# A decoder layer's cross attention: rotary scores as two products per head over stacked query parts

**Trace summary.** How to read it: one execution, slowest core, us unless ns; L and a number is a source line. 1 busy time by engine, 2 the same in 40 slices (tenths; PEclk the granted TensorE clock), 3 DMA queues, 4 the chain that set the end, 5 groups by cost and what they waited for, 6 DMA issues and landing times. The chain is left out here.

```text
span 2146.4 us, 34006 instructions
## 1 busy us (share of the span) xinstructions
PE 1954.3 (91%) x11470; PEld 1645.5 (77%) x11470; DVE 1424.7 (66%) x3420; ACT 1006.0 (47%) x2390; POOL 571.2 (27%) x510
## 2 busy tenths in 40 slices
PE   4999999999999999979995699999999999936886
PEld 3999999999999999858884477777777777724664
DVE  6566666666666666566654567676667676664885
ACT  3454545454545454453333344444444444454763
POOL 0232323232323232200000133333333333202432
PEclk9999999999999999879997699999999999977998
DMA  4101010101010101034421200000000000020000
GB/s 178 50 21 50 20 49 20 49 20 49 20 49 20 49 20 59 20 128 158 149 89 41 81 23 20 2 20 22 2 20 2 22 20 0 1 98 1 21 25 35
DMA packets 33412, 92.25 MB, mean 43 GB/s; under 512 B 3024, under 2 KB 4688, under 8 KB 31568
## 3 DMA queue, kind: packets, MB, share of 16 engines
q1 hardware_dynamic: 33360, 91.58, 11.8%
HBM read 66.41 MB, written 25.17 MB: 43 GB/s over the span
## 5 line engine op out<-in xcount | busy, mean ns | idle before, releaser
L1307 POOL TENSOR_TENSOR head_raw<-head_raw,x_rr 128x512 f32<-128x512 f32 x128 | 133.4, 1042 | 307.5 <-DVE x_rr L1390 307.5
L1340 ACT ACTIVATE head_raw<-head_raw,x_nb 128x256 f32<-128x256 f32 x256 | 128.5, 503 | 96.1 <-DVE x_nb L1410 96.1
L48 PE MATMUL a_bank<-a_wv_hi,xT_hi 128*128 128x256 f32 x512 | 144.5, 282 | 0.0
L49 PE MATMUL a_bank<-a_wv_lo,xT_hi 128*128 128x256 f32 x512 | 142.8, 279 | 0.0
L50 PE MATMUL a_bank<-a_wv_hi,xT_lo 128*128 128x256 f32 x512 | 142.7, 279 | 0.0
L365 POOL TENSOR_TENSOR a_prob<-a_prob,a_rr 128x512 f32<-128x512 f32 x64 | 67.3, 1073 | 259.1 <-DVE a_rr L573 259.1
L1405 DVE CUSTOM_DVE_ANT_0 head_raw<-x_s,t_mask 128x256 f32<-128x256 f32 x256 | 98.5, 422 | 51.2 <-PE x_s L50 44.7
L452 ACT ACTIVATE a_e<-a_bank 128x256 f32<-128x256 f32 x128 | 49.2, 384 | 176.3 <-PE a_bank L50 173.1
L472 ACT ACTIVATE a_prob<-a_prob,a_nb 128x128 f32<-128x128 f32 x256 | 99.3, 391 | 68.9 <-DVE a_nb L566 68.9
L535 DVE TENSOR_TENSOR a_kT_lo<-a_bank,a_kT_hi 128x512 fp32r<-128x512 f32 x64 | 44.3, 692 | 128.9 <-ACT a_kT_hi L454 128.9
L454 ACT ACTIVATE a_v_hi<-a_bank 128x512 fp32r<-128x512 f32 x64 | 38.3, 598 | 174.1 <-PE a_bank L50 174.1
(11 more groups left out here) (327 smaller groups left out, 6710.0 us busy)
## 6 DMA issues: line engine op xcount, KB each, us to landing
attT<-a_att SPq DMA_DIRECT2D x32, 512.0 KB, 2.6
head_raw<-attT SPq DMA_DIRECT2D x16, 1024.0 KB, 6.8
head_raw<-in_xw SPq DMA_DIRECT2D x8, 1024.0 KB, 4.8
X<-in_x SPq DMA_DIRECT2D x4, 1024.0 KB, 8.5
raw_q<-in_wq SPq DMA_DIRECT2D x8, 512.0 KB, 3.7
raw_k<-in_wk SPq DMA_DIRECT2D x8, 512.0 KB, 4.5
raw_v<-in_wv SPq DMA_DIRECT2D x8, 512.0 KB, 5.4
X<-in_wo SPq DMA_DIRECT2D x1, 4096.0 KB, 13.6
```

The source lines that it names most:

```text
L48: pe.matmul(out, lh, rh, start=first, stop=False)
L49: pe.matmul(out, lh, rl, start=False, stop=False)
L1307: pool.tensor_tensor(prob[:, t], prob[:, t], rr[:, t, :].unsqueeze(2).to_broadcast([P, 2, KEYS]), ALU.mult).then_inc(p_ready, 1)
L1340: ins = act.activation(prob[:, t, h, :], prob[:, t, h, :], ACT.Exp, bias=nb[:, t, h:h + 1], scale=X_SCALE, accum_out=rs[:, t, h:h + 1])
```

**Starting point.**

| what | before |
|---|---|
| time, median of 3 runs | 2147.67 us (2145.93 to 2147.75) |
| span of the profiled execution | 2146.4 us |
| TensorE busy, whole span | 1954.3 us (91%) |
| VectorE busy | 1424.7 us (66%) |
| ScalarE busy | 1006.0 us (47%) |
| GpSimd busy | 571.2 us (27%) |

**Task.**

```python
# b=8 sequences of 256 tokens, 16 heads of 128, query latent of 192, key latent of 128, rotary part of 64
kv_c = kv @ W_kvc
q_c = q @ W_dq
q_nope = (q_c @ W_uq).reshape(b, lq, H, HD).transpose(0, 2, 1, 3)
q_rope = (q_c @ W_qr).reshape(b, lq, H, R).transpose(0, 2, 1, 3)
k_nope = (kv_c @ W_uk).reshape(b, lk, H, HD)
v = (kv_c @ W_uv).reshape(b, lk, H, HD)
k_rope = kv_c @ W_kr                       # one rotary key for all heads
q_rope = _rope(q_rope, lq)
k_rope = _rope(k_rope, lk)
scores = (einsum('bhqd,bkhd->bhqk', q_nope, k_nope) + einsum('bhqr,bkr->bhqk', q_rope, k_rope)) / sqrt(192)
scores = where(key within the 8 before the query's id, scores, -1e30)
attn = softmax(scores)
out = einsum('bhqk,bkhd->bqhd', attn, v).reshape(b, lq, H * HD) @ W_o
```

**Change tried.** The rotary query of each head gets a tile of its own, in whose 128 rows the hi part stands in the head's 64 rows and the lo part in the other 64. The rotary key is held once, repeated in both halves of the rows, with no zeros. The rotary scores are then two products of 256 columns for each head (stacked query by key hi, by key lo). The rows of the rotary halves are reordered, so that the exchange in `rotate` is four operations of 32 rows in place of two of 64. ScalarE and GpSimd write the parts of the query head by head. The last product of the query latent's second chunk uses all 128 rows.

```diff
@@ latents
-                for h in range(2):
-                    act.activation(T["kr"][0][:, 2 * c:2 * c + 2, h, :], r3(kr[:, :], KEYS), ACT.Copy,
-                                   scale=rows_of[:, h:h + 1]).then_inc(kr_hi, 1)
+                act.activation(T["kr"][0][:, cols(c)], kr[:, :], ACT.Copy).then_inc(kr_hi, 1)
...
-                for h in range(2):
-                    dve.wait_ge(kr_hi, 2 * c + h + 1)
-                    dve.scalar_tensor_tensor(
-                        out=T["kr"][1][:, 2 * c:2 * c + 2, h, :], in0=r3(kr[:, :], KEYS),
-                        scalar=rows_of[:, h:h + 1], in1=T["kr"][0][:, 2 * c:2 * c + 2, h, :].bitcast(F32),
-                        op0=ALU.mult, op1=ALU.subtract).then_inc(kr_split, 1)
+                dve.wait_ge(kr_hi, c + 1)
+                dve.tensor_tensor(T["kr"][1][:, cols(c)], kr[:, :], T["kr"][0][:, cols(c)].bitcast(F32),
+                                  ALU.subtract).then_inc(kr_split, 1)
@@ rotate
-    H = P // 2
+    S = P // 4
     dve.tensor_tensor(r3(rot[:, :], KEYS), r3(ps[:, :], KEYS), table("cos", slice(0, P)), ALU.mult)
-    dve.tensor_tensor(r3(rot_swap[0:H, :], KEYS), r3(ps[H:P, :], KEYS), table("sin", slice(0, H)), ALU.mult)
-    return dve.tensor_tensor(r3(rot_swap[H:P, :], KEYS), r3(ps[0:H, :], KEYS), table("sin", slice(H, P)),
-                             ALU.mult)
+    for to, of in ((0, 1), (1, 0), (2, 3), (3, 2)):
+        rows = slice(to * S, (to + 1) * S)
+        ins = dve.tensor_tensor(r3(rot_swap[rows, :], KEYS), r3(ps[of * S:(of + 1) * S, :], KEYS),
+                                table("sin", rows), ALU.mult)
+    return ins
@@ cross_attention
-        qr = parts("qr", [P, CHUNK])
+        qr = sb("qr", [P, 2, CHUNK], F32R)
...
+        def own_half(h):
+            return slice(h * HALF, (h + 1) * HALF)
@@ GpSimd
-                pool.wait_ge(qr_hi, gc + 1)
-                pool.tensor_tensor(qr[1][:, :], rot[:, :], qr[0][:, :].bitcast(F32),
-                                   ALU.subtract).then_inc(qr_ready, 1)
+                for h in range(2):
+                    own, other = own_half(h), own_half(1 - h)
+                    pool.wait_ge(qr_hi, 2 * gc + h + 1)
+                    pool.tensor_tensor(qr[other, h], rot[own, :], qr[own, h].bitcast(F32),
+                                       ALU.subtract).then_inc(qr_ready, 1)
+                    pool.wait_ge(qr_ready, 2 * gc + h + 1)
+                    alone(pool, lone["pool"])
@@ ScalarE
-                act.activation(qr[0][:, :], rot[:, :], ACT.Copy).then_inc(qr_hi, 1)
+                for h in range(2):
+                    own = own_half(h)
+                    act.activation(qr[own, h], rot[own, :], ACT.Copy).then_inc(qr_hi, 1)
@@ TensorE
-                return pe.matmul(out[:, :], weight[:HALF], T["qc"][1][:HALF, 1, tok], start=False, stop=True)
+                return pe.matmul(out[:, :], weight, T["qc"][1][:, 1, tok], start=False, stop=True)
...
-                pe.wait_ge(qr_ready, g + 1)
+                pe.wait_ge(qr_ready, 2 * g + 2)
...
-                    mm3(pe, s_ps[t % 2][:, :], both(qr, ALL, tok),
-                        [x[:, seq].rearrange("p h k -> p (h k)") for x in T["kr"]], True, False)
+                    keys = slice(seq * KEYS, (seq + 1) * KEYS)
                     for h in range(2):
-                        mm = mm3(pe, s_ps[t % 2][:, h * KEYS:(h + 1) * KEYS], both(qa, ALL, h, tok),
-                                 both(T["kvT"], ALL, slice(seq * KEYS, (seq + 1) * KEYS)), False, h == 1)
+                        at = s_ps[t % 2][:, h * KEYS:(h + 1) * KEYS]
+                        mm3(pe, at, both(qa, ALL, h, tok), both(T["kvT"], ALL, keys), True, False)
+                        pe.matmul(at, qr[:, h, tok], T["kr"][0][:, keys], start=False, stop=False)
+                        mm = pe.matmul(at, qr[:, h, tok], T["kr"][1][:, keys], start=False, stop=True)
```

More of the change, by code:

```diff
@@ L1032, in latents @@
         away = sb("away", [P, TILES, KEYS])
-        rows_of = sb("rows_of", [P, 2])
         kv_ps, tok_ps, kr_ps = ([ctx.enter_context(nc.psum_tensor(f"k_{n}{i}", [P, 512], F32)) for i in range(2)]
@@ L1067, in _ @@
             sp.dma_start(ids_i[:, :], d["ids"]).then_inc(small_loaded, 16)
-            sp.dma_start(rows_of[:, :], d["rows_of"]).then_inc(small_loaded, 16)
             sp.dma_start(T["raw"][:, :, :], d["xw"][0]).then_inc(T["raw_loaded"], 16)
@@ L1087, in _ @@
             context(0)
-            act.wait_ge(small_loaded, 80)
+            act.wait_ge(small_loaded, 64)
             for c in range(CHUNKS):
@@ L1120, in _ @@
             context(0)
-            dve.wait_ge(small_loaded, 80)
+            dve.wait_ge(small_loaded, 64)
             dve.tensor_copy(ids[:, :], ids_i[:, :]).then_inc(ids_step, 1)
@@ L1384, in rotary @@
                 if not is_at(gc, 0):
-                    dve.wait_ge(qr_ready, gc)
+                    dve.wait_ge(qr_ready, 2 * gc)
                 rotate(dve, T, av_ps[0], rot, rot_swap).then_inc(rot_done, 1)
@@ L2144, in decoder_layer @@
                  "mask": sb("mask", [P, TILES, KEYS], BF16), "kvT": parts("kvT", [P, TOKENS]),
-                 "kv": parts("kv", [P, TILES, P]), "kr": parts("kr", [P, SEQS, 2, KEYS])}
+                 "kv": parts("kv", [P, TILES, P]), "kr": parts("kr", [P, TOKENS])}
             latents(nc, d, T, X, x1)
@@ L2181, in lay_out @@
     a["ctxT"] = f["ctx_2048"].reshape(CHUNKS, CHUNK, KD, P).transpose(0, 3, 2, 1)
-    kr = f["L0_xattn_W_kr"].reshape(P, 2, 1, 32)
-    a["wkv"] = np.concatenate([rows(f["L0_xattn_W_kvc"], KD), np.repeat(kr, 2, 2).reshape(P, 1, P)], 1)
+    kr = f["L0_xattn_W_kr"].reshape(P, 1, 64)
+    a["wkv"] = np.concatenate([rows(f["L0_xattn_W_kvc"], KD), np.repeat(kr, 2, 1).reshape(P, 1, P)], 1)
     a["wdq"] = rows(np.ascontiguousarray(filled(f["L0_xattn_W_dq"].T).T), KD)
@@ L2189, in lay_out @@
     a["cos"] = np.tile(np.cos(ang), (4, 1))
-    a["sin"] = np.concatenate([np.tile(-np.sin(ang), (2, 1)), np.tile(np.sin(ang), (2, 1))])
-    head_of_row = np.arange(P) // 32 % 2
-    a["rows_of"] = np.stack([head_of_row == 0, head_of_row == 1], 1).astype(np.float32)
+    a["sin"] = np.tile(np.concatenate([-np.sin(ang), np.sin(ang)]), (2, 1))
     uq = filled(f["L0_xattn_W_uq"]).reshape(QC * P, PAIRS, 2, P).transpose(1, 3, 2, 0)
@@ L2198, in lay_out @@
     qr = filled(f["L0_xattn_W_qr"]).reshape(QC, P, PAIRS, 2, 2, 32)
-    a["xwr"] = qr.transpose(2, 1, 0, 4, 3, 5).reshape(PAIRS, P, QC, P)
+    a["xwr"] = qr.transpose(2, 1, 0, 3, 4, 5).reshape(PAIRS, P, QC, P)
     a["up"] = rows(f["L0_ffn_w_up"].T, KD).reshape(P, -1)
```

**Effect.** Run time stayed within half a per cent, up by 0.18%.

The changed kernel takes 2149.68 us (median of 20 runs, 2148.51 to 2154.99), the kernel before 2147.1 us in the same comparison (median of 20 runs, 2145.72 to 2148.6). The ratio is 1.0018, with a 95% interval of 1.0011 to 1.0024: slower, by 0.1 to 0.25%, where 2146 us, a little faster, was forecast.

A forecast was written before the change was run, and what follows sets the result against it. TensorE was taken to set the pace, VectorE close behind. Nearly all of 2.0 us a step given back, 0.5 us kept in seven folding steps, 2.5 us lost once: about 2 us less, 2146 us, range 2128 to 2163.

The forecast's parts named there:

- TensorE loses 2.0 us of work a step: Cross attention: full-row query products save 1.2 us and two-product rotary scores 0.8 us a step, 64 us over 32 steps.
- VectorE gains 1.4 us a step, as 32 rows take as long as 64: Rotary exchange in the cross attention: four VectorE operations for two, each still 0.69 us, add 1.4 us a step.
- The slack of 0.8 us becomes a wait of 1.5 us: At TensorE's second turning, waiting for VectorE's lo part: the wait gives back nearly all of the 2.0 us a step.
- The seven steps that fold query weights keep 0.5 us: Cross attention steps that fold weights: each was to stay about 0.5 us shorter, seven times.
- The first rotary chain costs 2.5 us once: The exposed first rotary chain was to take about 2.5 us more, once.
- The way to the other side: Longer waits at every handover, GpSimd's second operation delaying the next step: 0.5 us lost a step, 2164 us.

**Why the prediction was wrong.**

The main cause of the measured outcome is the exchange on VectorE. With the change whole but the exchange of the cross attention in two operations again (its rotary query is then not the reference's, so it serves to measure only), the kernel took 2101.67 us, 45.5 us less than before the change; the two added operations of 0.69 us in each of 32 steps cost 48.0 us, with what the clock does behind them, and took all of that back. They stand ahead of the lo parts of the turned probabilities, for which TensorE waits. That part of the prediction was right. What it did not have is, first, TensorE's clock in the seven steps that fold weights, and second, the same exchange in the stage of the key latents. Both cost a few us, which is as much as lies between the 2146 us forecast and the 2149.68 us measured.

Point by point:

- *TensorE loses 2.0 us of work a step.* Right, measured 1.9: three times five query products in 3.4 us for 4.6, four score tiles in 4.87 us for 5.61. The last query product on 128 rows in place of 64, put alone into the kernel before, brought 27.8 us (2119.35 us). The Trainium skill, on the page "TensorEngine Tiling (Array Packing)", section "Key Properties", says that changing the tiling mode drains TensorE. The trace agrees, if a product of 64 rows among those of 128 is such a change, which no run here shows: it cost 0.4 us in gaps on both sides, though it has no more columns.
- *VectorE gains 1.4 us a step, as 32 rows take as long as 64.* Right: 2.79 us for 1.4.
- *The slack of 0.8 us becomes a wait of 1.5 us, because TensorE comes 1.2 us earlier and VectorE 1.1 us later; nearly all is given back.* Right for the plain steps: counted from the first query product, TensorE comes to the turning 1.05 us earlier (7.2 us for 8.3) and the lo part ends 0.9 us later (8.4 us for 7.5), the wait is 1.3 us, and the steps come out level, at 0.02 to 0.13 us less than before. The rest of the 1.9 us goes into the turning and the first output product behind it, some tenths as forecast. VectorE does not set the pace alone, though: with the change whole but the last query product on 64 rows again the kernel took 2179.09 us, 29.4 us more, since VectorE's chain starts from those products.
- *The seven steps that fold query weights keep 0.5 us.* This is the step that failed. They wait for VectorE too, and there the wait grew from 0.92 to 2.32 us. In the profiled execution the granted clock fell from 2.4 to 1.2 GHz at about the end of that wait in all seven (from 0.3 us before it to 1.2 us behind it), and stayed there for 3.4 us; from the wait's end to the next step's first product it took 8.0 us where it took 6.7 before. A folding step came out 0.6 to 0.9 us longer (the first 1.35) in place of 0.5 shorter. With products that nobody reads put into this wait, the clock did not fall, the folding step took 22.1 us for 22.6 before, the 0.5 us of the forecast, and the kernel took 2146.07 us, 0.9993 of before (0.9983 to 1.0003). The Trainium skill, on the page "TensorE: Matmul & The Clock Gate", Part 1, says that the engine's default state is the throttled one and that activity releases it; the clock of 0.52 behind the empty wait and of 1.00 behind the filled one agree.
- *The first rotary chain costs 2.5 us once.* Near: the wait of the first score product grew by 2.8 us, from 5.62 to 8.45. With the exchange in two operations it was 7.05 us, so half is the exchange and half the rest of the change, in which the query's parts are written head by head.
- *Nothing for the stage of the key latents.* This term was left out. The exchange in four operations runs there too, once for each of four chunks, and the stage took 37.2 us from its first rotary operation on where it took 34.2: 3.0 us more. The four kernels with four operations there take 37.2 us, the two with two 34.2 and 34.3. No run undid this part alone.
- *The way to the other side: waits at every handover, GpSimd's second half holding up the next step.* It did not happen. In the profile the only wait for the rotary query is that of the first step.

In the profiled executions the sum closes. Up to the first score product it is 3.5 us more: 0.5 less ahead of the key latents, 3.0 more in them, 1.75 less in the first three queries and 2.8 more in the first wait. Then come 5.7 us more in the seven folding steps, 1.7 us less in the other steps, and 1.1 us less behind the last step's first product: together 6.5 us, which is 2152.9 less 2146.4. So that the kernel with the filled wait took the very 2146 us of the forecast is in part luck: the 3.0 us of the key latents, which the forecast lacks, were made up by small gains elsewhere that it lacks too.

This execution is one of the longer ones, and how much of the median the clock takes stays in part open. Filling the wait brought 3.6 us on the median, clear of the spread of either kernel, where seven falls at 1.3 us would be 9. Over all 20 executions the mean granted clock goes from 0.953 to 0.959, and those above 2151 us have 0.953 to 0.956, those below 2150.4 us 0.957 to 0.959. That would fit fewer falls in the shorter ones. But the executions of the kernels whose profile shows no fall in the steps behind the first have 0.957 to 0.962, so the mean clock does not count these falls, and there is no trace of a shorter execution.

**What to carry to other kernels.**

Splitting one operation by rows does not share its time out: on VectorE each part took as long as the whole, and here two added ones, 1.4 us a step, undid nearly all of 1.9 us of saved matmul. So ask first who hands over to the engine that you make faster, and how much slack that handover has; with 0.8 us of slack, a saving on one side and an addition on the other meet in one wait. Look for every place that calls a helper which you lengthen: here a second caller cost 3.0 us that nobody had counted. And where a wait on TensorE becomes longer, look at the granted clock behind it before you count the wait at its length.

**What the runs showed of the hardware that was not expected.**

- A wait of 2.32 us in an otherwise dense run of products was followed by 3.4 us at 1.2 GHz, in each of seven steps of one execution; waits of 1.3 us in 23 steps of the same execution were not. The 2.32 us cost 1.3 us more than their length (8.0 us for 6.7 up to the next step). With the last query product on 64 rows again the same wait of 2.32 us had the same fall behind it, in all seven steps. That it is the wait's length that decides is not shown: no run varied it alone.
- In a row of 128-row products one of 64 rows, with as many columns, made five products take 1.56 us for 1.14.
